# A three-layer graph network and three more behind it: the outer part written anew

## The chip, the cores and the metric

The kernel runs on one core of a Trainium2 chip. Its metric is the device time of one execution in microseconds (us), lower is better. PE is the matmul engine, DVE the vector engine, ACT the scalar (activation) engine, POOL the general one, SP the queue that starts most transfers.

## The reference

64 graphs of 128 nodes with 256 features pass through four small graph networks. After each, the input of that network is added and a layer norm without gain follows. Cut to what matters:

```python
def net0(x, adj):                       # three layers
    for l in range(3):
        scores = leaky(x @ a_i + (x @ a_j).T + b, 0.2)
        attn = softmax(where(adj | eye, scores, -inf))
        h = norm(x + attn @ x) * g1 + beta1
        x = norm(h + gelu(h @ W1 + b1) @ W2 + b2) * g2 + beta2
    return x
def net1(x, adj):                       # "front"
    Wh = x @ W
    e = leaky(Wh @ a1 + (Wh @ a2).T, 0.2)
    p = softmax(where(adj > 0, e, -9e15))
    p = where(p < sixteenth_largest(p), 0, p)
    return elu(p @ Wh)
def net2(x, graph):                     # "mid": graph holds labels
    return x + x @ (W_0 + W_1).T + sum_j bias[graph[:, :, j]]
def net3(x, adj):                       # "back"
    h = x @ W.T + b
    p = softmax(where(adj == 0, -inf, (h @ attn) @ h.T))
    return elu(p @ h)
x = norm(x + net0(x, adj)); x = norm(x + net1(x, adj))
x = norm(x + net2(x, adj)); x = norm(x + net3(x, adj))
```

## The kernel before, in words

Everything works on groups of four graphs, of which there are 16 (`NG`). `first_network` runs 48 software-pipelined steps, 16 groups for each of three layers. The features of all groups stay in SBUF in `xs`. Each engine has its own instruction stream, written out by hand, with semaphores between them. In a step PE multiplies group t (`up`, `down`), while ACT, DVE and POOL prepare groups t+1 and t+2 and finish group t-1: `moments2` and `norm2_end` on DVE and `gain1`, `gain2` (two passes each over 128x1024) on POOL.

`other_networks` is the outer part. It starts when all engines have left the first block. It runs one pipeline of 16 groups over net1 (front, group i+2 in step i), net2 (mid, i+1) and net3 (back, i), plus the first norm (group i+3) and the last one (group i-1). The order inside a step is that of the calls in each engine's `step`. What the names mean:

- `enter` (POOL, L1032) adds the input x to the result of net0, giving `r1`; DVE's `moments`, POOL's `root` (L1017, the power -0.5) and ACT's `normed` make `u1` from it.
- Front: PE turns `u1` (L1154), multiplies it with W (`project`, L1180) and with the two score vectors (`score_columns`, L1191), spreads the column (L1199), DVE builds the scores (`front_scores`) and cuts to the sixteen largest (`largest`), PE turns the probabilities (L1162) and gathers rows of Wh (L1208).
- elu(x) is made as relu(x) + exp(-relu(-x)) - 1: ACT makes `neg` and `pos` (`signs`), then an exponential (`exp_less`); DVE adds the residual and -1 (`less_one`, L1387); POOL adds `pos` (`add_pos`, L1042).
- Mid: DVE compares labels with 16 constants (`hots`, L1333), PE counts them (L1217), multiplies (`mid`, L1228, L1230); DVE adds twice the input (`mid_sum`) into `r3`; DVE's `moments` and `normed` (L1323) make `u3`, which PE turns next (L1154 again).
- Back: PE applies W (`across`, L1239 with `wb`), then the score matrix (L1239 with `wat`), makes the scores (L1260), turns h back (L1249) and gathers (L1208). DVE masks and finds the largest (`back_softmax`).

The line in DVE's stream behind which PE waits once in each step is this one:

```python
normed(b, n3, r3, u3[own], [(bsum, b - 1), (u3_turned, 2 * b - 2)])
```

## Time and profile before

| | |
|---|---|
| median of 3 runs | 1950.55 us (1949.03 to 1954.86) |
| profiled execution, its own time | 1966.57 us |
| its span, first to last instruction | 1964.7 us |
| busy: PE, DVE, ACT, POOL | 1762.6, 1603.7, 1319.2, 873.7 us |
| mean granted clock of PE | 0.93 |
| first network / outer part | up to about 1296 us / from there to the end |

Times of instructions are starts and durations in us on the span's own scale. An instruction's duration overlaps the next one's start a little, so the difference of two starts is the price of what lies between them. A granted clock of 1.00 is 2.4 GHz, one of 0.50 is 1.2 GHz. An fp32 matmul in the source is two matmul instructions in the trace.

### The profile page before, as it was taken

Reading aid. Unit: us, or ns where it says so; the run is one execution under the profiler, and the core shown is the slowest. Engines: PE = TensorE matmul, PEld = TensorE weight load, DVE = VectorE, ACT = ScalarE, POOL = GpSimd, SP = SyncE. Lnnn points to the kernel's source line nnn. Section 1 sums busy time; section 2 is a strip of 40 time slices with the busy share of each in tenths; the row PEclk is TensorE's granted clock in tenths of the full one; section 3 lists DMA queues with packets and bytes.
Section 4 is the critical chain, followed back from the end, with each engine's and each line's share of the span. In section 5 each row is a group of like instructions: output and inputs, shape, how many; then the busy total and the mean of one; then the engine's idle time right before and its main releaser. Section 6 shows DMA issues by size and latency. Waiting matters only on the chain. (4 is left out here: it accounts for less than half of the span.)

```text
span 1964.7 us, 37634 instructions
## 1 busy us (share of the span) xinstructions
PE 1762.6 (90%) x10784; PEld 1254.9 (64%) x10784; DVE 1603.7 (82%) x4592; ACT 1319.2 (67%) x2794; POOL 873.7 (44%) x569
## 2 busy tenths in 40 slices
PE   4798899999999999999999999937899899899884
PEld 4566566667777777777777777625666666666652
DVE  5488888888888888888888888746788878888873
ACT  2586786777777777777777777524467666666764
POOL 2254564555555555555555555432323433433422
PEclk9898999999999999999999999976888888888887
DMA  8201100000000000001000000020100010010000
GB/s 288 74 17 33 32 6 11 5 0 0 0 0 0 0 0 0 0 0 32 0 0 0 0 0 0 1 65 17 33 28 28 27 53 27 27 53 11 11 22 33
DMA packets 49406, 45.84 MB, mean 23 GB/s; under 512 B 2400, under 2 KB 47760, under 8 KB 49360
## 3 DMA queue, kind: packets, MB, share of 16 engines
q1 hardware_dynamic: 48240, 42.52, 6.8%
q0 software_dynamic: 400, 1.97, 0.3%
q10 hardware_dynamic: 720, 0.81, 0.1%
q8 instruction: 20, 0.33, 0.1%
q14 instruction: 26, 0.21, 0.0%
HBM read 36.90 MB, written 8.39 MB: 23 GB/s over the span
## 5 line engine op out<-in xcount | busy, mean ns | idle before, releaser
L537 PE MATMUL bank<-w2h,gt 128*128 (+1 forms) x3072 | 570.7, 274 | 3.0 <-DVE b1c L611 3.0
L524 PE MATMUL bank<-ht,w1h 128*128 128x512 f16 x1536 | 464.2, 384 | 38.3 <-DVE gt L697 37.0
L423 ACT ACTIVATE gt<-bank,b1c 128x512 f16<-128x512 f32 x384 | 262.6, 684 | 293.7 <-PE bank L524 293.1
L537 PE MATMUL bank<-w2l,gt 128*128 (+1 forms) x1536 | 421.2, 274 | 0.0
L697 DVE TENSOR_TENSOR gt<-bank,gt 128x512 f16<-128x512 f32 x384 | 259.8, 687 | 109.8 <-ACT bank L425 109.7
L537 PEld LDWEIGHTS bank<-w2h,gt 128*128 128x128 f16 x3072 | 302.5, 98 | 59.9 <-DVE b1c L611 3.5
L273 POOL TENSOR_TENSOR rstd<-ve,half 128x4 f32<-128x4 f32 x96 | 97.7, 1018 | 513.4 <-DVE ve L662 403.3
L524 PE MATMUL bank<-ht,w1l 128*128 128x512 f16 x768 | 295.2, 384 | 0.0
L425 ACT ACTIVATE bank<-bank,b1c 128x512 f32<-128x512 f32 x384 | 251.1, 654 | 0.0
L524 PEld LDWEIGHTS bank<-ht,w1h 128*128 (+1 forms) x1536 | 147.8, 99 | 151.6 <-issue 47.1
L1017 POOL TENSOR_TENSOR n_rstd<-n_ve,half 128x4 f32<-128x4 f32 x64 | 80.2, 1254 | 367.4 <-DVE n_ve L1314 367.4
L733 DVE TENSOR_SCALAR z<-z,mv,rstd 128x256 f32<-128x256 f32 x192 | 195.5, 1077 | 1.1 <-POOL rstd L273 1.1
L537 PEld LDWEIGHTS bank<-w2l,gt 128*128 128x128 f16 x1536 | 151.2, 98 | 44.1
L628 DVE SCALAR_TENSOR_TENSOR junk<-xs,aw 128x256 f32 (+1 forms) x384 | 158.6, 477 | 0.1
L1154 PE MATMUL bank<-ident,u 128*128 128x128 f32 x384 | 67.0, 332 | 86.9 <-DVE u L1323 60.8
L524 PEld LDWEIGHTS bank<-ht,w1l 128*128 (+1 forms) x768 | 75.9, 99 | 93.0 <-issue 4.2
L291 POOL TENSOR_TENSOR xs<-z,g2b 128x1024 f32 (+1 forms) x48 | 113.0, 2354 | 43.5 <-DVE z L733 43.5
L1154 PEld LDWEIGHTS bank<-ident,u 128*128 128x128 f32 x384 | 55.1, 172 | 104.2 <-DVE u L1323 64.0
L284 POOL TENSOR_TENSOR hb<-hb,betab 128x1024 f32<-128x1024 f32 x48 | 118.3, 2465 | 6.5 <-POOL hb L281 5.2
L281 POOL TENSOR_TENSOR hb<-z,g1b 128x1024 f32<-128x1024 f32 x48 | 112.9, 2352 | 17.8 <-PE bank L503 17.0
L294 POOL TENSOR_TENSOR xs<-xs,beta2b (+1 forms) x48 | 112.9, 2352 | 6.9 <-POOL xs L291 5.7
L408 ACT ACTIVATE z<-z,drop,rstd 128x256 f32<-128x256 f32 x192 | 99.6, 590 | 20.2 <-DVE drop L684 20.2
(180 smaller groups left out, 3583.7 us busy)
## 6 DMA issues: line engine op xcount, KB each, us to landing
xs<-in_x SPq DMA_DIRECT2D x16, 512.0 KB, 4.2
xin<-in_x SPq DMA_DIRECT2D x16, 512.0 KB, 4.2
out<-y SPq DMA_DIRECT2D x16, 512.0 KB, 3.3
adji<-in_adj SPq DMA_DIRECT2D x28, 256.0 KB, 3.3
xin<-in_L_gnn_W SPq DMA_DIRECT2D x8, 512.0 KB, 3.6
gt<-in_L_gnn_W SPq DMA_DIRECT2D x2, 1024.0 KB, 18.1
z<-in_adj SPq DMA_DIRECT2D x4, 256.0 KB, 8.6
hb<-in_L_gnn_W SPq DMA_DIRECT2D x1, 1024.0 KB, 9.0
```

What stands on the lines that cost most here:

```text
L281: eng.tensor_tensor(out=hb[:, own, :, :], in0=z[:, :, :], in1=wide(g1b, l), op=ALU.mult)\
L284: eng.tensor_tensor(out=hb[:, own, :, :], in0=hb[:, own, :, :], in1=wide(betab, l), op=ALU.add)\
L291: eng.tensor_tensor(out=xs[:, slot, :, :], in0=z2[:, :, :], in1=wide(g2b, l), op=ALU.mult)\
L294: eng.tensor_tensor(out=xs[:, slot, :, :], in0=xs[:, slot, :, :], in1=wide(beta2b, l), op=ALU.add)\
L423: eng.activation(gt[:, 0, m, :], hid[HID[m]][:, :], ACT.Gelu, scale=1.0 / WS, bias=b1c[:, l, m:m + 1]).then_inc(gh_done, 1)
L425: eng.activation(hid[HID[m]][:, :], hid[HID[m]][:, :], ACT.Gelu, scale=1.0 / WS, bias=b1c[:, l, m:m + 1]).then_inc(gelu_done, 1)
L524: ins = eng.matmul(hid[HID[m]][:, :], w[:, l, k, m * 128:(m + 1) * 128], ht[own][:, a, k, :], start=(n == 0), stop=(n == 3 * KD - 1))
L537: ins = eng.matmul(pair(ff, g), gt[:, a, k, g * N:(g + 1) * N], w[:, l, k, :], start=(k == 0 and a == 0 and w is w2h and g % 2 == 0), stop ...
L628: eng.scalar_tensor_tensor(out=junk[:, a, :], in0=xs[:, slot, g, :], scalar=1.0, in1=aw[:, l, a * D:(a + 1) * D], op0=ALU.mult, op1=ALU.mu ...
L697: eng.tensor_tensor(out=gt[:, 1, m, :], in0=hid[HID[m]][:, :], in1=gt[:, 0, m, :], op=ALU.subtract)\
L733: ins = eng.tensor_scalar(z2[:, g, :], z2[:, g, :], mv2[:, g, 0:1], rstd2[:, g:g + 1], ALU.subtract, ALU.mult)
L1154: ins = eng.transpose(banks[k][:, g * N:(g + 1) * N], src[:, g, k * 128:(k + 1) * 128], ident[:, :])
```

## The change

The first network gets the first norm: for the last layer POOL's steps have `enter` (now in place in `xs`) and `root3`, DVE's have `moments3`, ACT's have `norm3`, and the order of `gain1` and `gain2` and the place of `norm2_end` are swapped; one step more at the end on POOL and DVE, two or three on ACT. In the outer part:

- Front: the score vectors are folded with W once, and DVE multiplies rows of `xs` with them (`cols`, eight instructions a step), as the first network does. PE gathers rows of `xs` with the probabilities first (`gather_across`, its result is already turned), then projects. The first turn of `u1` and `score_columns` are gone. The leaky relu is a relu on ACT (`bend`) and one DVE pass.
- Masks: POOL makes them from the adjacency (`mark`), and PE adds them in PSUM through an identity matmul (`spread`, `back_scores`).
- Mid: twice the input is folded into the weights, so that the residual is in PSUM, and the moments and `normed` of n3 read PSUM.
- Back: W, the score matrix and W again are multiplied once in a set-up into `mq`; a step has one product with `mq` (`queries`), one with W (`values`) and no turn back.
- elu(x) is relu(x) + min(exp(x), 1) - 1: ACT makes exp straight from PSUM (`grown`) and relu (`kept`), DVE adds the residual with the minimum (`capped`); the -1 falls out in the norm that follows. 
- The loops of the outer part are written out. Steps now go from -2 to 17. In step i front is group i+1 (its scores i+2), mid and the first half of back are group i, the second half of back is group i-1, and the last norm is of group i-2.

```diff
...
+            def enter(s, b):
...
+                    eng.tensor_tensor(out=xs[:, slot, :, :], in0=xs[:, slot, :, :], in1=xin[:, b, :, :], op=ALU.add)\
+                       .then_inc(entered, 1)
...
+                if ends:
+                    enter(t - 2, own)
                 if there(t - 1):
                     root(var2_ready, rstd2_ready, ve2, rstd2, t - 1)
-                if there(t + 1):
-                    gain1(t + 1, layer(t + 1), 1 - own)
-                if there(t - 1):
-                    gain2(t - 1, layer(t - 1))
+                if ends:
+                    if there(t - 1):
+                        gain2(t - 1, layer(t - 1))
+                    if there(t + 1):
+                        gain1(t + 1, layer(t + 1), 1 - own)
+                    root3(t - 2)
...
                 gelu(t, l, 0)
...
+                if ends:
+                    norm3(t - 3)
                 gelu(t, l, 1)
...
+                if ends:
+                    norm2_end(t - 1)
                 gelu_low(t, 3)
                 gelu_low(t, 4)
-                norm2_end(t - 1)
+                if ends:
+                    moments3(t - 2)
+                else:
+                    norm2_end(t - 1)
                 head_low(t + 1, 1 - own)
...
+            def mark(s, b):
...
+                    eng.tensor_scalar(mk[:, s & 3, :, :], adji[:, b, :, :], 0.0, -3e38, ALU.is_equal, ALU.mult)\
+                       .then_inc(mk_ready, 1)
...
             def step(i, own):
                 root(n3, i)
+                root(n4, i - 2, shift=True)
+                mark(i + 3, 1 - own)
+                name_labels(i + 3, 1 - own)
                 add_pos(i + 1, r2, fsum, posf, fpos, u2_raw)
-                enter(i + 3, 1 - own)
                 add_pos(i - 1, y[1 - own], bsum, posb, bpos, y_raw)
                 root(n2, i + 1)
-                root(n1, i + 3, shift=True)
-                root(n4, i - 1, shift=True)
...
+            def grown(s, banks, agg_ready, ri, ri_ready, e, e_ready, e_read):
...
+                        ins = eng.activation(e[:, g, :], pair(banks, g), ACT.Exp, scale=ri[:, g:g + 1])
...
+            def kept(s, banks, ri, pos, pos_ready, pos_read):
...
-                        eng.activation(neg[:, g, :], pair(banks, g), ACT.Relu, scale=ri_less[:, g:g + 1])\
-                           .then_inc(neg_ready, 1)
...
                         ins = eng.activation(pos[:, g, :], pair(banks, g), ACT.Relu, scale=ri[:, g:g + 1])
...
-                    eng.activation(flat(neg), flat(neg), ACT.Exp, scale=-1.0).then_inc(expn, 1)
...
+            def spread(s):
...
+                        eng.transpose(fs[:, g * N:(g + 1) * N], ec[:, G + g:G + g + 1].to_broadcast([128, 128]),
+                                      ident[:, :])
+                        ins = eng.matmul(fs[:, g * N:(g + 1) * N], identb[:, :], mk[:, s & 3, g, :],
+                                         start=False, stop=True, skip_group_check=True)
...
+            def gather_across(s):
...
+                            ins = eng.matmul(fa[k][:, g * N:(g + 1) * N], xs[:, s, g, k * 128:(k + 1) * 128],
+                                             ptf[:, g, :], start=True, stop=True)
...
+            def queries(s):
...
+                            ins = eng.matmul(mc[o][:, :], mq[:, k, o * 128:(o + 1) * 128], u3t[:, k, :],
+                                             start=(k == 0), stop=(k == KD - 1))
...
+            def values(s):
...
+                            eng.matmul(pair(bb, g), u3t[:, k, g * N:(g + 1) * N], wb[:, k, :],
+                                       start=(k == 0), stop=False)
+                        ins = eng.matmul(pair(bb, g), onesb[:, :], b3m[:, :], start=False, stop=True)
...
-                    eng.scalar_tensor_tensor(out=flat(dst), in0=flat(neg), scalar=-1.0, in1=flat(base),
-                                             op0=ALU.add, op1=ALU.add).then_inc(sum_ready, 1)
...
+                    eng.scalar_tensor_tensor(out=flat(dst), in0=flat(e), scalar=1.0, in1=flat(base),
+                                             op0=ALU.min, op1=ALU.add).then_inc(sum_ready, 1)
...
             def step(i, own):
...
+                back_max(i - 1)
+                largest(i + 1)
+                back_recip(i - 1)
+                moments(i, n3, lambda g: pair(mc, g), mout, per=2)
+                moments(i - 2, n4, lambda g: y[own][:, g, :], y_raw, shared=True)
+                normed(i, n3, lambda g: pair(mc, g), u3[own], [(u3_turned, 2 * (i - 1))])
+                cols(i + 2)
+                capped(i - 1, eb, bexpd, u3[1 - own], y[1 - own], bsum,
+                       [(out_done[1 - own], ((i - 1) >> 1) * 16)])
+                capped(i + 1, ef, fexpd, xs[:, i + 1, :, :] if there(i + 1) else None, r2, fsum)
+                for part in range(3):
+                    hots(i + 1, part)
+                front_scores(i + 2)
+                moments(i + 1, n2, lambda g: r2[:, g, :], u2_raw)
+                hots(i + 1, 3)
+                normed(i + 1, n2, lambda g: r2[:, g, :], r2)
...
```

**PE, outer part, from the gather of one step to the first product of back.** Before (here `u_1` is what n3's `normed` made), and after (there it is `u_0`):

```order
L1208 MATMUL bank<-hh,ptb 128x256 x2
L1180 MATMUL bank<-wf,u1t 128x256 x8
L1154 MATMUL bank<-ident,u_1 128x128 x8
L1191 MATMUL bank<-wa,u1t 128x2 x8
L1239 MATMUL bank<-u3t,wb 128x512 x2
L1199 MATMUL bank<-ident,ec 128x128 x4
```

```order
L1274 MATMUL bank<-ptf,xs 128x128 x8
L1252 MATMUL bank<-identb,lab 128x128 x4
L1294 MATMUL bank<-hh,ptb 128x256 x4
L1284 MATMUL bank<-wf,aggt 128x256 x8
L1235 MATMUL bank<-ident,u_0 128x128 x8
L1328 MATMUL bank<-u3t,mq 128x512 x4
```

The 16 tiny products of L1191 are gone, the gather stands ahead of the projection, and the products of back are 4 calls instead of 8.

**DVE, outer part, one step from `normed` of n3 to its end.** Before, with `hot` the label comparisons, and after:

```order
L1387 SCALAR_TENSOR_TENSOR r<-negf,u_1 128x1024
L1333 TENSOR_SCALAR hot<-labt 128x512 x4
L1323 TENSOR_SCALAR u_0<-r,n_mv,n_rstd 128x256 x4
L1333 TENSOR_SCALAR hot<-labt 128x512 x8
L1387 SCALAR_TENSOR_TENSOR y<-negb,u_1 128x1024
L1333 TENSOR_SCALAR hot<-labt 128x512 x4
```

```order
L1436 TENSOR_SCALAR u_1<-bank,n_mv,n_rstd 128x256 x4
L1456 SCALAR_TENSOR_TENSOR junk,ec<-xs,war 128x256 x8
L1502 SCALAR_TENSOR_TENSOR y<-eb,u_0 128x1024
L1502 SCALAR_TENSOR_TENSOR r<-ef,xs 128x1024
L1446 TENSOR_SCALAR hot<-labt 128x512 x12
L1466 SCALAR_TENSOR_TENSOR vf<-bank,vf 128x512
L1470 TENSOR_REDUCE nmf<-vf 128x4
L1446 TENSOR_SCALAR hot<-labt 128x512 x4
L1436 TENSOR_SCALAR r<-r,n_mv,n_rstd 128x256 x4
```

`normed` of n3 now reads a PSUM bank, and twelve label comparisons stand together, directly behind the front's `r`. The moments of n2 stand between the last two groups of `hot` and the scores; they are left out here.

**POOL, outer part, from n3's root to that of n2 in one step.** Before and after:

```order
L1017 TENSOR_TENSOR n_rstd<-n_ve,half 128x4
L1042 TENSOR_TENSOR r<-r,posf 128x1024
L1032 TENSOR_TENSOR r<-xin,xs 128x1024
L1036 COPY lab<-adji 128x512
L1042 TENSOR_TENSOR y<-y,posb 128x1024
L1017 TENSOR_TENSOR n_rstd<-n_ve,half 128x4
```

```order
L1091 TENSOR_TENSOR n_rstd<-n_ve,half 128x4
L1095 TENSOR_TENSOR n_shift<-n_drop,n_rstd 128x4
L1102 TENSOR_SCALAR mk<-adji 128x512
L1109 CAST lab<-adji 128x512
L1115 TENSOR_TENSOR r<-r,posf 128x1024
L1115 TENSOR_TENSOR y<-y,posb 128x1024
L1087 TENSOR_SCALAR n_ve<-n_mv 128x4
```

The wide add of `enter` (L1032) has left, `mark` has come, and the two adds of `pos` stand back to back.

## Rows read from the trace of the kernel before

**Rows 1.** The page, its first line.
```profile
span 1964.7 us, 37634 instructions
```

**Rows 2.** Windows; columns: stretch, length, busy time of PE, PEld, DVE, ACT, POOL, granted clock.
```profile
100.00:1280.00 1180.00, 1148.91 (x7806) 811.13 (x7804) 1037.57 (x2782) 877.22 (x1731) 617.10 (x342) 0.99 0.02 6
1604.70:1642.40 37.70, 33.58 (x164) 24.36 (x164) 31.82 (x103) 24.56 (x61) 14.21 (x12) 0.86 0.11 35
1604.70:1613.30 8.60, 8.56 (x28) 6.42 (x29) 6.24 (x24) 3.33 (x7) 4.08 (x2) 0.50 0.01 4
```

**Rows 3.** Timeline of PE, one steady step; columns: start, duration, line, operation, count, idle before.
```profile
1604.74 1.97 PE L1154 MATMUL bank<-ident,u 128*128 128x128 f32 x8 [3.36 <-DVE u L1323]
...
1616.04 1.05 PE L1217 MATMUL bank<-hot,pick 128*32 128x512 bf16 x16
1617.02 3.70 PE L1239 MATMUL bank<-hht,wat 128*128 128x512 f32 x8
1620.56 1.04 PE L1154 MATMUL bank<-ident,u 128*128 128x128 f32 x8
1621.50 2.02 PE L1260 MATMUL bank<-hht,hat 128*128 128x128 f32 x16
...
1624.92 1.97 PE L1208 MATMUL bank<-wh,ptf 128*128 128x256 f32 x8
1626.73 1.03 PE L1228 MATMUL bank<-wm,u2t 128*128 128x256 f32 x4
...
1631.07 1.03 PE L1208 MATMUL bank<-hh,ptb 128*128 128x256 f32 x4
...
1635.14 3.72 PE L1180 MATMUL bank<-wf,u1t 128*128 128x256 f32 x16 [0.37 <-ACT u1t L1066]
1642.40 1.97 PE L1154 MATMUL bank<-ident,u 128*128 128x128 f32 x8 [3.54 <-DVE u L1323]
```

**Rows 4.** Timeline of PE, the same place in three other steps.
```profile
1379.03 1.97 PE L1154 MATMUL bank<-ident,u 128*128 128x128 f32 x8 [4.34 <-DVE u L1323]
...
1865.20 1.09 PE L1154 MATMUL bank<-ident,u 128*128 128x128 f32 x8 [1.05 <-DVE u L1323]
...
1924.97 1.97 PE L1154 MATMUL bank<-ident,u 128*128 128x128 f32 x8 [4.48 <-DVE u L1323]
```

**Rows 5.** Timeline of DVE and POOL while the pipeline fills.
```profile
1338.24 8.05 DVE L1333 TENSOR_SCALAR hot<-labt 128x512 bf16<-128x512 bf16 x16
1338.40 2.34 POOL L1042 TENSOR_TENSOR r<-r,posf 128x1024 f32<-128x1024 f32 x1 [7.51 <-DVE r L1387]
...
1340.70 2.39 POOL L1032 TENSOR_TENSOR r<-xin,xs 128x1024 f32<-128x1024 f32 x1
```

**Rows 6.** Timeline of DVE in the step of rows 3.
```profile
1599.04 5.64 DVE L1323 TENSOR_SCALAR u<-r,n_mv,n_rstd 128x256 f32<-128x256 f32 x4 [0.21 <-POOL n_rstd L1017]
1604.60 1.70 DVE L1333 TENSOR_SCALAR hot<-labt 128x512 bf16<-128x512 bf16 x8
1606.22 1.21 DVE L1387 SCALAR_TENSOR_TENSOR y<-negb,u 128x1024 f32<-128x1024 f32 x1
...
1617.20 1.38 DVE L1323 TENSOR_SCALAR u<-r,n_mv,n_rstd 128x256 f32<-128x256 f32 x4
...
1632.08 0.89 DVE L1306 BATCH_NORM_STATS2 n_st<-r 128x6 f32<-128x256 f32 x2
...
1634.29 0.15 DVE L1314 TENSOR_SCALAR n_ve<-n_mv 128x1 f32<-128x1 f32 x1
```

**Rows 7.** Timeline of ACT in the same step.
```profile
1624.74 1.08 ACT L1066 ACTIVATE hh<-bank 128x512 f32<-128x512 f32 x2
...
1627.23 0.47 ACT L1092 ACTIVATE negf<-bank,rif_less 128x256 f32<-128x256 f32 x1
```

**Rows 8.** Timeline of POOL at the end of the first network.
```profile
1288.52 1.02 POOL L273 TENSOR_TENSOR rstd<-ve,half 128x4 f32<-128x4 f32 x1 [8.24 <-DVE ve L727]
...
1293.45 2.34 POOL L294 TENSOR_TENSOR xs<-xs,beta2b 128x1024 f32<-128x1024 f32 x1
```

More of the change, by code:

```diff
@@ L17 @@
 STEPS = L * NG
+LAST = STEPS - NG
 EPS = 1e-5
@@ L741, in _, with step @@
             low_halves()
-            def step(t, own):
+            def step(t, own, ends=False):
                 if isinstance(t, int) and t > 0:
@@ L942, in other_networks, with steps @@
         block = ctx.enter_context(nc.Block())
[L944 to L953 removed]
+        def steps(step, first=-3):
+            for i in range(first, NG + 2):
                 step(i, i % 2)
         def there(s):
[L957 removed]
+            return 0 <= s < NG
         @block.sync
@@ L1074, in one_out, with bend, exps @@
                     eng.activation(dst, src, ACT.Copy).then_inc(done, 1)
-            def exps(s, vt, nm, rs, scores_ready, done):
+            def bend(s):
+                if there(s):
+                    eng.wait_ge(fspread, s + 1)
+                    eng.wait_ge(si_ready, s + 1)
+                    wait(eng, fturn, s)
+                    for g in range(G):
+                        ins = eng.activation(vf[:, g, :], fs[:, g * N:(g + 1) * N], ACT.Relu, bias=si[:, g:g + 1],
+                                             scale=1.0 - SLOPE)
+                    ins.then_inc(fbent, 1)
+            def exps(s, src, dst, nm, rs, scores_ready, done):
                 if there(s):
@@ new lines, in step @@
+            def step(i, own):
+                turn_features(i, r2, n2.done, fa, u2_turned)
+                count(i)
+                if i == 0:
+                    eng.wait_ge(wm_ready, 1)
+                    eng.wait_ge(bias_ready, 1)
+                mid(i)
+                turn_probs(i + 1, vf, ftop, fs, fturn, fchain, i + 2)
+                turn_probs(i - 1, vb, bexp, bs, bturn, bexp, i)
+                gather_across(i + 1)
+                turn_labels(i + 1, 1 - own)
+                gather(i - 1)
+                project(i + 1)
+                turn_features(i, u3[own], n3.done, mc, u3_turned)
+                spread(i + 2)
+                if i == 0:
+                    eng.wait_ge(mq_done, 1)
+                    eng.wait_ge(b3_ready, 1)
+                queries(i)
+                values(i)
+                back_scores(i)
@@ L1471, in layer @@
+            eng.wait_ge(war_done, 1)
+            middle()
+            back()
+            steps(step, first=-2)
 def layer(s):
```

654 lines of the change are left out of this document (342 added, 312 removed).

## The prediction

> **What bounds the kernel now.** I read the windows first. Between 100 and 1280 us PE is busy for 1148.9 of 1180 us at a granted clock of 0.99 [rows 2]: the first network is PE's, 24.8 us a step, and hides whatever the others do. The outer part is different: a step takes 37.7 us, PE is busy for 33.6 of them, and the mean clock is 0.86 [rows 2]. The timeline of PE says why. It stands still once a step, 3.36 us at 1604.74 and 3.54 at 1642.40, each time for DVE's `normed` of n3 [rows 3], and behind the wait it runs at 1.2 GHz: the window from 1604.7 to 1613.3 has a clock of 0.50 over 8.6 us [rows 2], and eight turns take 1.97 us there and 1.04 at 1620.56 [rows 3]. So a step is 37.7 = 3.4 of waiting + some 4.3 of half clock (half of 8.6) + about 30 of real PE work. DVE is late because its four passes take 5.64 us, where the four at 1617.20 take 1.38 [rows 6]. The reason: sixteen label comparisons, 1.70 for eight when undisturbed [rows 6], take 8.05 us [rows 5] while POOL runs two wide adds of 2.34 and 2.39 right behind each other. DVE's fast SBUF passes stand still for the whole of an add; one gets through between the two. The step that starts at 1865.20 has a wait of only 1.05 us, and its turns take 1.09: no fall of the clock [rows 4]. POOL has no group left to `enter` there.
>
> **What the change does to PE's work.** Prices are differences of starts [rows 3]: eight turns 0.94, the count 0.98, four products of 512 in fp32 (eight in the trace) 3.54, sixteen trace products of 128 2.06, eight of 256 1.81, `mid` 4.34 less four turns 0.47, so 3.87, and `project` 3.5. Gone are a turn (0.94), the sixteen tiny products of L1191 (at most the 2.06 of L1260) and the turn back (0.94). The two products with `wb` and `wat` (7.1) become `queries` (3.54) and `values` (3.87, priced as `mid`): +0.3. New are eight bf16 mask products (0.8, half of L1260's sixteen at most), and `gather_across` is sixteen of 128 for eight of 256: +0.25. From about 30 (in which small waits are) that leaves some 27 us at full clock.
>
> **What it does to the loop.** That isn't the step's length, since PE takes `r` of n2 first in a step, and DVE makes it last. I follow that loop from the moment that DVE has it (0). After a wait PE is at half clock for 8.6 us: turn 1.9, count 2.0, ACT's copy of the count 0.6 (1.08 for two copies) [rows 7], then `mid` from 4.5, of which 2.05 us' worth is done at 8.6 and the rest at 10.4. Turns of both probabilities 0.94, a copy 0.2 beyond them, `gather_across` 2.06, labels 0.65, `gather` 1.81, `project` 3.5: 19.6. ACT's last two exponentials (0.36 pitch at most 0.47 each) [rows 7]: 20.4. `capped` 1.15 (1.21) [rows 6]: 21.6. Twelve comparisons 2.55: 24.1. ACT has by then copied `u3t` and made `pos`, 2.5 us behind its exponentials, at 22.9; so POOL's two adds start in the middle of the comparisons, as they do in the fill [rows 5], and cost 4.7: 28.8. Two 512-wide passes for the scores 1.4, moments 2.1 (1632.08 to 1634.29) [rows 6], POOL's root with the added small passes 1.5 (1.02) [rows 8], `normed` 1.4: **35.2 us**. PE is through with its own step (turn, `spread`, `queries` 3.54, `values` 3.9, `back_scores` 2.5 behind 19.6) at 31.6, so it waits 3.6 us, as long as now, and the half clock is there again. The step sustains itself at 35.2 and is only 2.4 us shorter than now.
>
> What is hidden: `largest` and both moments of n3 and n4 end before `turn u3` at 19.6, with 4 us in hand; `normed` of n3 reads PSUM, has no wide add beside it, and isn't late any more. `cols` (eight passes, a third of 1.21 each, 2.8) ends near 18.5 and `capped` of back at 19.6, 0.8 before the front's exponentials: cover for `mark` of that length, no more. ACT was busy for 24.6 of 37.7 us [rows 2] and loses a norm, two exponentials of 1024 and two copies while it gains `bend`.
>
> `mark` has no row. I bound it by nothing and by half a wide add, 1.2 us, and take 0.7, which the cover hides; 1.2 costs 0.4 a step if it stops `cols`, 6 us in all.
>
> The Trainium skill, "SBUF — State Buffer", section "SBUF: two separate sides", says that the port pair of DVE and POOL is an exclusive lock for a whole instruction, and that DVE passes with two SBUF inputs take it as well. On the first half the trace agrees (8.05 us) [rows 5]. By the second `mark` and the label copy behind it would both stop `cols`; an estimate by that rule is 0.7 us a step and 1932 in the end.
>
> **First network.** Each of its last 16 steps gets a POOL add (2.34), moments (2.1) on DVE and a norm (about 2) on ACT. ACT is busy 877 of 1180 us, DVE 1037 and POOL 617 [rows 2], so each has 3 to 11 us idle in a step; and `norm2_end` now runs ahead of POOL's wide passes and loses its stop. I take 0; the bounds are -0.5 and +1 a step (-8, +16). Its tail gets longer: behind the last wide pass at 1293.45 [rows 8] come root, add 2.3, moments 2.1, root 1.7 and norm 2.0, so the outer part starts 10 us later, near 1306.5.
>
> **The sum.** Set-up to the first `cols` 20 (same transfers, two more chains of products), its scores and exponentials 9, then one front with nothing beside it 30, and 19.6 to PE's first turn of `u3`: 1385, against 1379.0 now [rows 4]. Then 14 steps of 35.2, 493. The last one has no new scores and, PE having less to do, reaches its turn sooner: 26.5. From there to the end: back 12, exponentials to `pos` 8, add, moments, root, norm 8, store 3.5: 31.6 (now 39.8 from 1924.97) [rows 4]. Together 1936 for the span, 1964.7 now [rows 1], 28.7 less. The profiled execution took 1966.57, 1.9 more than its span, and 16 more than the median of the runs; I take the 28.7 off the median: **1922 us**, 1.5% faster. What a measurement of this kernel can tell from no change is about 0.3%, 6 us.
>
> **Rivals.**
> - *The comparisons get through* (a). If DVE's short passes hold POOL off, or `pos` comes 1.3 us later, 4.7 and then the half clock (4.1, mid ends at 6.4) go; the loop is 26.4 and PE's own work with its small waits the bound, 28 us a step. 15 steps of -7.2: 1922 - 108 = 1814. For it: the eight comparisons at 1604.60 show no stop. Against it: the same two adds in the same place stopped them in the fill [rows 5]. 14%.
> - *Stopped, but the clock holds* (b). 31.1 us a step, 1922 - 62 = 1860. For it: 1865.20 kept its clock. Against: that wait was 1.05, and I get 3.6 where 3.36 was enough [rows 3, 4]; a mixture of steps lands here too. 14%.
> - *Half clock for longer* (c), the slower side. PE now stands 0.6 us for the copied count inside the slow stretch; if the stretch grows for it, each microsecond past 8.6 costs 0.5 a step up to `project`. It decides above 13.2 us (2.3 a step more eats the whole gain); at 15 us it is 3.2 x 15 = 48: 1970. Against: no such row in the steady steps, PE's work behind the wait is dense there too. 15%.
> - *Norm not absorbed* (d): +1 us in 16 steps, 1938; inside my own range.
>
> The Trainium skill, "TensorE: Matmul & The Clock Gate", section "HAM oscillation", warns that gaps between bursts bring the half clock back each time. The trace agrees [rows 3, 4]; by it alone (b) would be left out.
>
> **How the numbers follow.** 57% for 1922, whose own range is 1903 (half clock 2 us shorter, first network better) to 1945 (`mark`, the norm, fill 8 us more). To hold 8 in 10 the range leaves out most of (a) and the upper half of (c): 1838 to 1960. Faster by over 0.3% (below 1944.7): nearly all of 57, and (a), (b): 0.80. Within: some of the first and of (c): 0.06. Slower (above 1956.4): 0.14.
>
> **What would show it.** Steps of 35 us between PE's turns of `u3`; a wait of 3 to 4 us before L1235 on `r`, released by DVE L1436, with a clock of 0.50 behind it; L1446 (twelve) near 7 us beside L1115; no wait for `u_` of n3; L1456 without idle behind it; first network within 8 us up to 1280. I am wrong if the comparisons aren't stopped, if the clock stays at 1.00, or if another queue, ACT's `kept` ahead of `bend` above all, holds the scores.

## The result, and the profile after

| | before | after |
|---|---|---|
| median of 4 runs | 1952.7 us (1949.0 to 1958.8) | 1831.2 us (1826.4 to 1846.0) |
| profiled execution, its own time | 1966.57 us | 1829.35 us |
| span | 1964.7 us | 1827.4 us |
| ratio, after to before | | 0.9374, 95% interval 0.9333 to 0.9415 |

6.3% faster, where 1.5% was forecast; 1831 lies below the range given. The page of the changed kernel, its first line, and its windows with the columns of [rows 2], for the first network and for one steady step of the outer part, from one turn of `r` to the next:

```profile
span 1827.4 us, 36201 instructions
```

```profile
100.00:1280.00 1180.00, 1139.10 (x7818) 806.56 (x7818) 1047.81 (x2899) 903.80 (x1786) 673.72 (x410) 1.00 0.04 12
1473.96:1502.13 28.17, 25.90 (x161) 20.14 (x161) 24.57 (x95) 19.65 (x54) 13.45 (x12) 1.00 0.10 29
```

The step is 28.17 us, not 35.2, and the clock is 1.00 through it. Timeline of PE in one steady step, with the columns of [rows 3]:

```profile
1445.78 1.09 PE L1235 MATMUL bank<-ident,r 128*128 128x128 f32 x8 [0.84 <-DVE r L1436]
...
1448.65 1.10 PE L1316 MATMUL bank<-wm,u2t 128*128 128x256 f32 x4 [0.79 <-ACT cnt L1147]
...
1453.91 2.05 PE L1274 MATMUL bank<-ptf,xs 128*128 128x128 f32 x16 [0.25 <-ACT ptf L1147]
...
1461.25 1.04 PE L1235 MATMUL bank<-ident,u 128*128 128x128 f32 x8
...
1463.32 3.70 PE L1328 MATMUL bank<-u3t,mq 128*128 128x512 f32 x8 [0.36 <-ACT u3t L1139]
...
1473.96 1.09 PE L1235 MATMUL bank<-ident,r 128*128 128x128 f32 x8 [0.87 <-DVE r L1436]
```

The wait stands where the prediction put it, at the turn of `r`, but it is 0.87 us long instead of 3.6. The reason is on DVE and POOL. First the fill, then the steady step:

```profile
1349.94 4.66 DVE L1446 TENSOR_SCALAR hot<-labt 128x512 bf16<-128x512 bf16 x12
...
1461.51 1.22 DVE L1502 SCALAR_TENSOR_TENSOR y<-eb,u 128x1024 f32<-128x1024 f32 x1
1462.65 1.22 DVE L1502 SCALAR_TENSOR_TENSOR r<-ef,xs 128x1024 f32<-128x1024 f32 x1
1463.79 2.51 DVE L1446 TENSOR_SCALAR hot<-labt 128x512 bf16<-128x512 bf16 x12
1467.25 0.69 DVE L1466 SCALAR_TENSOR_TENSOR vf<-bank,vf 128x512 f32<-128x512 f32 x1 [0.95 <-ACT vf L1155]
...
1472.52 1.38 DVE L1436 TENSOR_SCALAR r<-r,n_mv,n_rstd 128x256 f32<-128x256 f32 x4 [0.93 <-POOL n_rstd L1091]
```

```profile
1350.37 2.46 POOL L1115 TENSOR_TENSOR r<-r,posf 128x1024 f32<-128x1024 f32 x1 [5.93 <-ACT posf L1182]
...
1464.88 3.63 POOL L1115 TENSOR_TENSOR r<-r,posf 128x1024 f32<-128x1024 f32 x1 [3.77 <-ACT posf L1182]
1468.47 2.37 POOL L1115 TENSOR_TENSOR y<-y,posb 128x1024 f32<-128x1024 f32 x1
```

In the fill the add takes 2.46 us and the comparisons 4.66: the add got in between two of them and stopped the next. In the steady step the comparisons take 2.51, and the add takes 3.63, 1.3 more than an add needs: it was kept out and had to stand until they were through. In all 15 steps behind the fill it is kept out, for 1.0 to 1.3 us. ("Let in" and "kept out" are used in this sense from here on; a row is a run of DVE passes with no gap between them.)

Where the 137.3 us between the two spans lie (from the first product with `w2h` of the network's 13th step on):

| stretch | before | after | change | predicted change |
|---|---|---|---|---|
| to the 13th step | 410.0 | 397.7 | -12.3 | 0 |
| to the network's last product | 875.2 | 886.8 | +11.6 | 0 |
| to PE's first turn of `u3` | 93.8 | 92.8 | -1.0 | +6.0 |
| 15 steps, to its last turn | 545.9 | 418.3 | -127.6 | -26.4 |
| to the end | 39.8 | 31.8 | -8.0 | -8.2 |

The first line is chance: among the kernels here that share this part, the 13th step starts anywhere between 393 and 412 us, and the difference arises in the first eight steps. The profiled execution of before lies 14 us over its median, which fits that. The fourth line is the miss, the second a smaller one that the first hid (a step here runs from the first product with `w2h` to the next step's).

### The profile page after: what moved, and what is told of

Read it like the earlier page. It is cut to its first block and busy times, and to the rows that moved or that the text cites. A ratio compares the mean times of both kernels' runs of the same rounds, so it can differ in the third digit from the quotient of the medians.

```text
span 1827.4 us, 36201 instructions
## 1 busy us (share of the span) xinstructions
PE 1629.7 (89%) x10748; PEld 1184.8 (65%) x10748; DVE 1506.0 (82%) x4605; ACT 1271.5 (70%) x2749; POOL 926.8 (51%) x650
## 5 line engine op out<-in xcount | busy, mean ns | idle before, releaser
L690 DVE SCALAR_TENSOR_TENSOR junk<-xs,aw 128x256 f32 (+1 forms) x384 | 172.5, 512 | 0.0
L812 DVE TENSOR_SCALAR z<-z,mv,rstd 128x256 f32<-128x256 f32 x192 | 158.8, 887 | 3.4 <-POOL rstd L289 3.4
L307 POOL TENSOR_TENSOR xs<-z,g2b 128x1024 f32<-128x1024 f32 (+1 forms) x48 | 113.1, 2355 | 52.7 <-DVE z L812 52.7
L310 POOL TENSOR_TENSOR xs<-xs,beta2b 128x1024 f32<-128x1024 f32 (+1 forms) x48 | 112.9, 2351 | 5.7 <-POOL xs L307 3.5
L1087 POOL TENSOR_SCALAR n_ve<-n_mv 128x4 f32<-128x4 f32 x48 | 14.1, 295 | 188.3 <-DVE n_mv L1428 188.3
L734 DVE SCALAR_TENSOR_TENSOR z<-bank,rinv,xs 128x256 f32<-128x256 f32 x192 | 79.6, 477 | 27.6 <-POOL hb L300 14.8
L554 PE MATMUL bank<-xs,pts 128*128 (+1 forms) x384 | 93.4, 387 | 0.7 <-ACT pts L448 0.7
```

The lines of the kernel that those rows point to most:

```text
L307: eng.tensor_tensor(out=xs[:, slot, :, :], in0=z2[:, :, :], in1=wide(g2b, l), op=ALU.mult)\
L310: eng.tensor_tensor(out=xs[:, slot, :, :], in0=xs[:, slot, :, :], in1=wide(beta2b, l), op=ALU.add)\
L690: eng.scalar_tensor_tensor(out=junk[:, a, :], in0=xs[:, slot, g, :], scalar=1.0, in1=aw[:, l, a * D:(a + 1) * D], op0=ALU.mult, op1=ALU.mu ...
L812: ins = eng.tensor_scalar(z2[:, g, :], z2[:, g, :], mv2[:, g, 0:1], rstd2[:, g:g + 1], ALU.subtract, ALU.mult)
```

## The experiments

"Steps" are the outer part's steady steps. The ratio is to before, with its interval; "one" is a single time.

| run | steps, us | time, us | ratio |
|---|---|---|---|
| b_hold | 33.5 | 1893.7 | 0.9667 (0.9619 to 0.9714) |
| a_late | 28.2 to 34.6 | 1866.6, one | |
| a_phase | 28.1 or 34.3 | 1900.5, one | |
| a_one | 34.2 | 1899.0 | 0.9732 (0.9700 to 0.9765) |
| a_one_held | 28.4 | 1840.9 | 0.9431 (0.9371 to 0.9490) |
| a_stop | 34.1 | 1921.5 | 0.9807 (0.9744 to 0.9869) |
| a_pphase | 28.2 to 28.5 | 1839.9, one | |
| a_border | 31.0 to 34.7 | 1921.9, one | |
| a_resid | 34.1 | 1917.1 | 0.9809 (0.9764 to 0.9855) |
| a_net | 28.2 | 1843.3 | 0.9431 (0.9392 to 0.9470) |
| a_enter | 28.2 | 1858.3 | 0.9510 (0.9460 to 0.9560) |
| a_enter2 | 28.2 | 1828.9 | 0.9330 (0.9282 to 0.9378) |
| a_bend | 28.2 | 1829.2 | 0.9376 (0.9339 to 0.9414) |
| a_best2 | 27.6 | 1817.7 | 0.9300 (0.9234 to 0.9367) |

### Was the reading of before right?

**b_hold**, on the kernel before:

```diff
                 root(n3, i)
+                if there(i):
+                    eng.wait_ge(n3.done, i + 1)
                 add_pos(i + 1, r2, fsum, posf, fpos, u2_raw)
```

> The kernel before, with one wait more: POOL starts its two wide adds of a step (the front's r and enter) only when normed of n3 is through. Nothing else changes. Theory S (the step of before is long because these adds stop normed, PE then waits 3.4 us and runs 8.6 us at half clock): normed takes about 1.4 us for 5.64, PE's wait at the turn of u3 goes from 3.4 to near nothing, the clock stays at 1.00, and a step takes about 30 us for 37.7, so some 15 x 7.5 = 110 us less and 1840 in all, which is nearly all that the whole change gave. Rival W (another wait takes its place, since the adds and with them the moments of n2 come 1.6 us later): PE waits behind the turn of n2 for 2 us or more, steps stay above 34, and the time is above 1900.

Timeline of DVE, POOL and PE in a steady step:

```profile
1621.29 1.38 DVE L1325 TENSOR_SCALAR u<-r,n_mv,n_rstd 128x256 f32<-128x256 f32 x4 [0.22 <-POOL n_rstd L1017]
1622.59 1.70 DVE L1335 TENSOR_SCALAR hot<-labt 128x512 bf16<-128x512 bf16 x8
1624.20 1.22 DVE L1389 SCALAR_TENSOR_TENSOR y<-negb,u 128x1024 f32<-128x1024 f32 x1
1625.34 0.89 DVE L1335 TENSOR_SCALAR hot<-labt 128x512 bf16<-128x512 bf16 x4
...
1622.75 5.69 POOL L1042 TENSOR_TENSOR r<-r,posf 128x1024 f32<-128x1024 f32 x1 [1.59 <-DVE u L1325]
...
1637.21 1.94 PE L1156 MATMUL bank<-ident,u 128*128 128x128 f32 x8 [2.45 <-DVE u L1325]
```

Both theories were half right. `normed` takes 1.38 for 5.64, PE's wait at the turn of `u3` is gone, and a step falls from 37.7 to 33.5. But the held add comes 0.16 us behind the first of eight comparisons and is kept out for 3.3 us (5.69 for 2.35), through these, `y` and four more; the moments of n2 come late, and PE waits 2.3 to 2.8 us at the turn of n2. One wait line gives half of what the whole change gave; the account of before holds.

### Stopped or not: one clearing

**a_phase** and **a_one** put clearings (a memset of a single column, which moves the next start by 8 ns) on DVE ahead of the row of comparisons; **a_one_held** has POOL wait as well:

```diff
# a_phase: range(max(0, i - 1)) instead of one
+                if there(i + 1):
+                    eng.memset(slack[:, 0:1], 0.0)
                 for part in range(3):
                     hots(i + 1, part)
# a_one_held, POOL
+                if there(i + 1):
+                    eng.wait_ge(hot_ready, 4 * (i + 1) + 3)
                 add_pos(i + 1, r2, fsum, posf, fpos, u2_raw)
```

> The changed kernel, in which DVE clears i-1 single columns ahead of the comparisons of step i, 0 to 14 of them, so that POOL's add of r meets the row of comparisons at another place in every step (now it always comes 1.1 us behind the first). Theory R (which of the two engines has to wait is settled by who comes first: comparisons that already run back to back keep POOL out to their end): in all steps where at least one comparison runs when the add arrives POOL's add takes 2.35 us plus the rest of the comparisons, and they take 2.5 us; only where the add comes ahead of the first are they stopped. Rival G (an add that arrives early among them gets in between two, as it did in the fill of both kernels, and one that arrives late does not): the earlier the add meets them, the more steps show comparisons of 4.7 us or more; a border at some count of comparisons.

> The changed kernel with one single-column clearing by DVE (8 ns) ahead of the twelve comparisons of every step; nothing else. In the run with a growing number of clearings the adds stopped the comparisons in the steps with one to eleven of them, and did not where there was none. Theory T (a few ns in the meeting of the two engines settle who waits): in all or nearly all steady steps the comparisons take 6.8 us for 2.5, PE's wait is 4 us for 0.87, the clock falls behind it, a step takes about 34.2 us for 28.2, and the time is 1831 + 14 x 6.1 = about 1916. Rival V (what did it there was something else that differed from step to step): the comparisons take 2.5 us and the time is that of the changed kernel, 1831 within 15.

> The same clearing, and POOL waits for the twelve comparisons before it starts the first of its two adds. Theory H (the whole 6 us come from the stop, and to hold POOL back costs nothing, since an add that arrives among the comparisons has to wait for their end anyway): comparisons 2.5 us, steps of 28.1 to 28.3 us, the time of the changed kernel, 1831 within 15. Rival K (the add starts later than by chance now, since a semaphore lies between, and the moments of n2 behind it come later): steps of 28.5 or more.

a_one, timelines of DVE, POOL and PE, and its windows:

```profile
1508.72 6.63 DVE L1448 TENSOR_SCALAR hot<-labt 128x512 bf16<-128x512 bf16 x11
...
1509.61 2.42 POOL L1117 TENSOR_TENSOR r<-r,posf 128x1024 f32<-128x1024 f32 x1 [3.77 <-ACT posf L1184]
1511.98 2.40 POOL L1117 TENSOR_TENSOR y<-y,posb 128x1024 f32<-128x1024 f32 x1
...
1521.88 1.20 PE L1237 MATMUL bank<-ident,r 128*128 128x128 f32 x8 [4.06 <-DVE r L1438]
```

```profile
1521.88:1556.09 34.21, 28.75 (x160) 21.44 (x161) 28.80 (x96) 19.85 (x54) 12.26 (x12) 0.90 0.08 23
1521.88:1529.00 7.12, 6.33 (x32) 3.85 (x33) 4.70 (x25) 3.13 (x11) 0.00 (x0) 0.56 0.00 0
```

Eight nanoseconds turn the step from 28.17 to 34.21 us, in 11 of the 15 steps behind the fill. In the other four, two at either end, the add comes 1.40 us behind the first comparison and is kept out, clearing or not; so T is right, but the time is 1899 us and not 1916. In the eleven the add meets the row where it does without the clearing, 1.09 us behind its first comparison, but goes in at once (2.42 us), and two comparisons stand for the two adds. Of the 6.04 us, 3.2 are PE's longer wait (4.06 for 0.86) and 2.85 are the clock: PE is busy for 28.75 instead of 25.90 with the same work. In a_phase 11 steps did this, those with 1 to 11 clearings. The two with 12 and 13 did not; there the add came 1.20 us behind the first comparison instead of 0.95 to 1.11. Theory R is out, and what rival G expected is there, a border with the early arrivals let in. a_one_held shows no stop and steps of 28.40: the 6 us come from the stop alone, and to rule it out costs 0.23 us a step, less than what rival K feared and more than H's nothing.

**a_stop** makes the prediction's case outright:

```diff
+                if there(i + 1):
+                    eng.wait_ge(fpos, i + 2)
+                    for c in range(6):
+                        eng.memset(slack[:, c:c + 1], 0.0)
                 for part in range(3):
```

> The changed kernel, in which DVE waits for the front's posf and clears six single columns before it starts the twelve comparisons, so that POOL's wide add stands ahead of them instead of arriving among them. It makes the case on which the prediction rested. Theory P (the prediction's own account: an add that has started stops the comparisons for its whole length, 4.7 us for the two, and PE's longer wait then costs half clock): comparisons 7 us for 2.5, start 1.3 us later, PE's wait for r above 5 us, clock 0.50 behind it, step 36 to 38 us for 28.2, in all 1950 to 1975. Rival O (comparisons hold POOL off also when they come second, or overlap with it): twelve comparisons stay near 2.5 us, the step grows only by the later start, about 0.4 to 1.3 us, 1837 to 1850.

```profile
1519.91 0.10 DVE L1532 MEMSET slack<- 128x1 f32 x6 [0.93 <-ACT posf L1184]
1519.97 6.84 DVE L1448 TENSOR_SCALAR hot<-labt 128x512 bf16<-128x512 bf16 x12
...
1519.99 2.48 POOL L1117 TENSOR_TENSOR r<-r,posf 128x1024 f32<-128x1024 f32 x1 [3.78 <-ACT posf L1184]
```

Comparisons of 6.84 us and a PE wait of 5.13 are theory P's; steps of 34.1 and 1921 us are less than its 36 and 1950. It had added the late start and a full 4.3 us for the clock; the start is hidden in the 0.95 that DVE waits for the scores anyway, and the clock costs 1.7.

### Where in the row POOL arrives

**a_pphase** leaves DVE alone and has POOL clear i-1 columns ahead of its add; **a_border** has 3(i-1) of them, and ACT makes `posf` ahead of the copies of `u3t`:

```diff
                     eng.wait_ge(pos_ready, s + 1)
+                    for c in range(clear):
+                        eng.memset(slack[:, c:c + 1], 0.0)
# a_border, ACT
+                kept(i + 1, fa, rif, posf, fpos, u2_raw)
                 banks_out(i, mc, u3_turned, lambda k: u3t[:, k, :], u3t_done)
-                kept(i + 1, fa, rif, posf, fpos, u2_raw)
```

> The changed kernel, in which POOL clears i-1 single columns between its waits and the add of r in step i, 0 to 14 of them, while DVE's row of instructions is untouched. So the add meets the same twelve comparisons later and later. Theory F (an open competition at each meeting, settled by the instant of arrival): the steps divide into some with comparisons of 2.5 us and some with 6.8 us, in no simple order; which arrivals lead where is what the run is for. Rival Q (DVE's row decides alone: without a clearing ahead of the comparisons they keep POOL out, whenever it comes): 2.5 us in all steps, steps of 28.2 to 28.5 us.

> The changed kernel, in which ACT makes posf ahead of the copies of u3t, which lets POOL's add of r arrive some 0.95 us earlier, at about 0.15 us behind the start of the comparisons for 1.09, and POOL clears 3(i-1) single columns ahead of the add in step i (about 28 ns each three, as measured), so that the arrival moves back to about 1.2 us from step to step. DVE's row is untouched. Theory Y (young rows let POOL in: in all kernels without a clearing ahead of the row adds that arrived within 0.47 us of its start got in, and those that came 1.09 us or more behind did not): the early steps show comparisons of 6.8 us, the late ones 2.5 us, with one border between 0.47 and 1.09 us. Rival Q (the row decides alone, and the fill differs from the steady steps for another reason): 2.5 us in all steady steps.

One step of each, DVE and POOL; a_pphase:

```profile
1609.03 2.51 DVE L1450 TENSOR_SCALAR hot<-labt 128x512 bf16<-128x512 bf16 x12
...
1610.09 1.53 POOL L1118 MEMSET slack<- 128x1 f32 x7 [3.74 <-ACT posf L1186]
1610.32 3.43 POOL L1119 TENSOR_TENSOR r<-r,posf 128x1024 f32<-128x1024 f32 x1
```

and a_border:

```profile
1656.43 7.29 DVE L1450 TENSOR_SCALAR hot<-labt 128x512 bf16<-128x512 bf16 x12
...
1656.57 0.67 POOL L1118 MEMSET slack<- 128x1 f32 x21 [2.82 <-DVE r L1506]
1657.20 2.39 POOL L1119 TENSOR_TENSOR r<-r,posf 128x1024 f32<-128x1024 f32 x1
```

Through a_pphase POOL comes 1.06 us or more behind the row's start, and all steady steps keep it out, even its tiny clearings (seven of them take 1.53 us); the mixture of theory F does not come. In a_border its first clearing comes 0.14 us behind the start (0.4 in four steps near the ends), and every step lets it in, its clearings and both adds. So Q is out as a rule for all arrivals. Y's forecast for the late steps failed too: the clearings did not move POOL's first arrival, and once they are in, the later add gets in at every place up to 1.74 us. So the run didn't look for the border. What stands is a count: over all steps of the changed kernel's runs without a clearing by DVE ahead of the row, POOL was let in wherever it came within 0.47 us of the first comparison, and kept out wherever it came 1.06 us or more behind it. With such a clearing the border lies between 1.11 and 1.20.

The distance to the first comparison is not the whole rule. In b_hold an add at 0.16 us was kept out, with `normed` of n3 directly ahead of the comparisons; in the fill of the kernel before one at 0.16 us was let in [rows 5]. No run changes what stands ahead of the row and nothing else. Why a row that has run for a while closes up stays open.

**a_resid** undoes one part: the residual of mid is made by DVE in SBUF again.

```diff
-                moments(i, n3, lambda g: pair(mc, g), mout, per=2)
+                mid_sum(i)
+                moments(i, n3, lambda g: r3[:, g, :], r3_ready, per=2)
```

> The changed kernel with one part undone: the residual of mid is not folded into the weights. DVE adds twice the input to the product in two passes into SBUF (2 x 0.7 us), and the moments and normed of n3 read SBUF; normed then takes 1.4 us for 1.9. Theory X (DVE's row is on the path from n3 to r of n2, since it has next to no idle time there): a step gets 0.9 us longer, 29.1, and the time 14 us, about 1845. Rival Y (normed of n3 from SBUF is stopped again by POOL, as it was before the change): normed above 3 us, steps of 30.5 or more, 1865 or more. Rival Z (DVE has that much room): 28.2 to 28.4, 1831 to 1836.

```profile
1520.53 6.84 DVE L1448 TENSOR_SCALAR hot<-labt 128x512 bf16<-128x512 bf16 x12
...
1520.69 2.35 POOL L1117 TENSOR_TENSOR r<-r,posf 128x1024 f32<-128x1024 f32 x1 [2.37 <-DVE r L1504]
```

None of the three. `normed` is not stopped, and DVE's row is 0.9 us later as in X, but that lets the add meet the comparisons 0.16 us behind their start instead of 1.09. It gets in, and the step is 34.1 us. A part worth 0.9 us decides over 6.

### What a wait costs in clock

**a_late** clears a 512-wide row 0 to 7 times (0.53 us each) ahead of `normed` of n2:

```diff
+                    if n is n2 and s > 1:
+                        for c in range((s - 1) // 2):
+                            eng.memset(block_[:, c, :], 0.0)
                     for g in range(G):
```

> The changed kernel, in which DVE clears a 512-wide scratch row 0 to 7 times in front of normed of n2, one time more in every second step (0 in the steps of groups 0 to 2, 7 in that of group 15). It asks which length of PE's wait for the turn of r takes the clock away, and what a late turn costs. The undisturbed wait is 0.87 us. Theory C (clock falls somewhere between a wait of 1.05 and one of 3.36 us, as the traces of before have it, and then costs about 4.3 us a step): up to 2 or 3 clearings each adds only its own length to the step; beyond, a step gets 4 us longer at once and shows 0.50 for 8.6 us behind the wait. Rival N (in the changed kernel the work behind the wait is dense enough to keep the clock): steps grow by the clearings alone, 0.3 to 0.6 us each, and the clock stays at 1.00 throughout.

```profile
1500.42 1.09 PE L1237 MATMUL bank<-ident,r 128*128 128x128 f32 x8 [1.75 <-DVE r L1441]
...
1559.08 1.51 PE L1237 MATMUL bank<-ident,r 128*128 128x128 f32 x8 [2.29 <-DVE r L1441]
...
1621.51 1.97 PE L1237 MATMUL bank<-ident,r 128*128 128x128 f32 x8 [2.84 <-DVE r L1441]
```

```profile
1683.70:1718.28 34.58, 29.80 (x160) 22.38 (x160) 26.80 (x100) 19.76 (x54) 13.45 (x12) 0.87 0.08 23
```

Theory C holds in kind. In a_late, up to a wait of 1.76 us the clock stays; at 2.29 and 2.30 it falls to 0.50 for 3.4 us; at 2.84 in one step of two; at 3.37 once for 10.2 us (that window) and once not; at 3.8 to 4.2 for 6.8. Measured by PE's busy time over the 25.90 us of a step without one, a fall costs 1.3 us (0.50 for 3.4 us), 2.9 (6.8) or 3.9 (10.2). Whether it comes is in part chance, and it is not as even as in the kernel before. With waits of 2.3 to 2.8 the clock fell in 7 steps of b_hold and stayed in 5. In a_border it stayed behind the three turns with waits of 2.3 to 2.6 and fell behind all nine with 2.7 to 3.4. There PE also waits 1.82 us for `u3t` in each step; one of these 13 waits, at 1725.25, was followed by 3.4 us at 0.50.

### The first network's 11.6 us

All of it lies in 11 steps, the 35th to the 45th, those with the extra norm at full load: 25.6 us each (26.0 the first two) for 24.7. Three runs looked for the cause:

```diff
# a_net, ACT
-                if ends:
-                    norm3(t - 3)
                 gelu(t, l, 1)
+                if ends:
+                    norm3(t - 3)
# a_enter, POOL: enter(t - 2) at a step's start becomes, behind root3(t - 2),
+                    enter(t - 1, 1 - own)
# a_enter2: and ahead of that
+                            eng.wait_ge(si_ready, t + 4)
+                            eng.wait_ge(rinv_ready, t + 3)
```

> The changed kernel, in which ACT makes the last layer's extra norm behind the second gelu of a step instead of ahead of it. Steps 35 to 45 of the first network take 25.6 us in the changed kernel and 24.7 in the one before. Theory A (ACT's queue: the norm waits for POOL's root, ends only at 1063.84, and the gelu behind it makes PE wait 1.14 us once a step): that wait goes, these steps take 24.7 us again, and the time falls by 11 us to about 1820. Rival D (it is DVE, which has 2.1 us of moments more and meets one wide add more): the steps stay above 25.3 us, the time within 4 us of the changed kernel's.

> The changed kernel, in which POOL adds the input of a group (enter) at the end of a step of the first network, one step earlier for the group, instead of at a step's start. Moving ACT's norm moved nothing, and in the trace DVE's first column pass (L690) takes 1.60 us for 0.41 beside POOL's add that ends at 1059.1, DVE's z and gt come 1.2 us later, and PE waits 1.14 us for gt. Theory S (that stop is the whole loss of the first network): POOL's wide adds end 2.35 us earlier, the column pass takes 0.41 again, PE's wait goes, steps 35 to 45 take 24.7 us for 25.6, and the time falls by 11 us to about 1820. Rival M (DVE's moments, 2.1 us, are too much by themselves, or the moved add stops other DVE passes instead): steps stay above 25.2 us and the time within 5 us of 1831.

> As the run with the earlier enter, but POOL starts the moved add only when DVE is through with the column passes, their small sum and the reciprocal. In that run the moved add stood over DVE's four-column sum (L695, 2.20 us for 0.23) and the first column pass was stopped again, so that PE waited 3.2 us. Theory S (stops of DVE's SBUF passes by POOL's wide adds are the whole loss of the first network): with the adds out of their way the sum takes 0.23 and the first column pass 0.41, PE's wait goes, steps 35 to 45 take 24.7 us for 25.6, and the time falls by 11 us to about 1820. Rival M (the moved add now meets other passes, or the moments of 2.1 us are too much by themselves): steps above 25.2 us and no gain.

| | step | first column pass on DVE | PE's wait for `gt` |
|---|---|---|---|
| before | 24.57, 24.77 | 0.42 | 0 to 0.3 |
| after | 25.63 | 1.60 | 1.14 |
| a_net | 25.63 | 1.61 | 1.15 |
| a_enter | 28.6, 29.4 | 0.95 or 1.24, and 2.20 for the small sum | 3.18 |
| a_enter2 | 25.02 | 0.99 | 0.53 |

The groups of column passes between 1000 and 1240 us (minimum, median and maximum in ns), of the changed kernel and of a_enter2, and the small sum in a_enter:

```profile
L690 DVE SCALAR_TENSOR_TENSOR junk<-xs,aw x72: 412/416/1618, 1006.5 to 1215.2; 128x256 f32<-128x256 f32 x72
```

```profile
L696 DVE SCALAR_TENSOR_TENSOR junk<-xs,aw x72: 413/414/1006, 1011.5 to 1214.7; 128x256 f32<-128x256 f32 x72
```

```profile
1071.11 2.20 DVE L695 TENSOR_SCALAR si<-sij,ab 128x4 f32<-128x4 f32 x1
```

ACT's place is excluded: moving the norm moved nothing. In a_enter the moved add stood over a sum of four columns. In a_enter2 the first column pass is stopped for 0.61 us less, PE waits 0.61 less, and the step is 0.61 shorter: that much of the loss is POOL's wide add over that pass, one to one. This is half of the stop (0.61 of 1.19) and two thirds of the loss of 0.96 a step. That the rest has the same cause, as S says, is likely but not shown, and the time (1829 for the 1820 expected) does not show even the gain beside the chance of the first eight steps.

### A faster version

**a_bend** moves one call on ACT; **a_best2** adds a_enter2's move and divides the row:

```diff
# both, ACT
+                bend(i + 2)
                 kept(i - 1, bb, rib, posb, bpos, y_raw)
-                bend(i + 2)
# a_best2, DVE: two parts of hots, front_scores, moments of n2, two parts of hots
# a_best2, POOL, ahead of add_pos(i + 1, ...)
+                    eng.wait_ge(hot_ready, 4 * (i + 1) + 2)
```

> The changed kernel, in which ACT makes the bent scores ahead of the relu of back instead of behind it. Nothing is taken away. In the steady step DVE stands 0.95 us for these scores behind the comparisons, and PE stands 0.87 us for r at the end of the chain that this opens. Theory B (that chain is the step's length): DVE's stand goes, PE's wait falls to 0.1 or less, a step takes 27.3 to 27.5 us, and the time falls by 10 to 13 us to about 1819. Rival E (something else arrives just as late, POOL's second add for the back above all, or the comparisons now meet the add otherwise and are stopped): 28.1 us or more, and 34 if they are stopped.

> Three things together on the changed kernel: enter moved as in the run beside it, ACT's bent scores ahead of the relu of back, and the comparisons divided, eight ahead of the scores and eight behind the moments of n2, with POOL's first add held until the first eight are through. What limited the step was POOL's add, which waits for the end of twelve comparisons: it would start 0.7 us earlier and run beside the two passes that read PSUM. Theory B: r of n2 is ready 0.5 to 0.7 us earlier, PE's wait for it goes from 0.87 to 0.2, steps of 27.5 to 27.7 us for 28.2, and with the first network's 11 us the time is 1808 to 1814. Rival G: the last eight comparisons are stopped by POOL's second add and r comes as late as now, steps of 28.2 or more, 1820 and above.

a_bend is rival E's: DVE's stand of 0.95 for the scores is gone, a stand of 0.93 for POOL's `r` has come two passes later, and the step is 28.17 again. POOL in one step of it:

```profile
1496.84 3.63 POOL L1115 TENSOR_TENSOR r<-r,posf 128x1024 f32<-128x1024 f32 x1 [3.77 <-ACT posf L1182]
1500.44 2.35 POOL L1115 TENSOR_TENSOR y<-y,posb 128x1024 f32<-128x1024 f32 x1
1502.76 0.42 POOL L1087 TENSOR_SCALAR n_ve<-n_mv 128x4 f32<-128x4 f32 x1
```

The limit is POOL: its first add waits for the end of all twelve comparisons, the second follows without a gap, and the root, for which DVE then stands 0.93 us, comes behind both. a_best2, DVE and POOL in a steady step, and its window:

```profile
1566.06 1.70 DVE L1454 TENSOR_SCALAR hot<-labt 128x512 bf16<-128x512 bf16 x8
1568.06 0.69 DVE L1474 SCALAR_TENSOR_TENSOR vf<-bank,vf 128x512 f32<-128x512 f32 x1 [0.30 <-ACT vf L1163]
...
1572.27 1.82 DVE L1454 TENSOR_SCALAR hot<-labt 128x512 bf16<-128x512 bf16 x8
...
1567.85 2.36 POOL L1121 TENSOR_TENSOR r<-r,posf 128x1024 f32<-128x1024 f32 x1 [4.47 <-DVE hot L1454]
```

```profile
1548.11:1575.71 27.60, 25.95 (x162) 20.05 (x161) 24.73 (x94) 19.66 (x54) 12.18 (x12) 1.00 0.10 29
```

The add starts 1.8 us behind the row's start and runs beside the two passes for the scores. PE has no wait for `r` left, a step takes 27.60 us, and PE is busy for 25.95 of them. 1817.7 us (1816.3 to 1834.7) is 13.5 below the changed kernel, though above the 1808 to 1814 expected; the steps account for 14 x 0.57 = 8 in the outer part and 9 x 0.6 = 5 in the first network.

## Why the prediction missed

- **The step that failed** is this one: "so POOL's two adds start in the middle of the comparisons, as they do in the fill, and cost 4.7: 28.8". The adds do start there, 1.09 us behind the first comparison where the sum had 1.3. But the comparisons lose 0 in the changed kernel's steady steps, because they keep the add out, and 4.3 us in a_one, where it is let in. Everything behind it in the sum (PE's wait of 3.6, the half clock, 35.2) hangs on it: with the stop present a step is 34.2, without it 28.17.
- **What spoke against it in the profile of before** was a row of its steady steps, for POOL's add of `y`, beside the last four comparisons of the row, which had been running for 2.9 us with `y` between:

```profile
1607.35 0.89 DVE L1333 TENSOR_SCALAR hot<-labt 128x512 bf16<-128x512 bf16 x4
...
1607.51 2.94 POOL L1042 TENSOR_TENSOR y<-y,posb 128x1024 f32<-128x1024 f32 x1 [3.30 <-DVE y L1387]
```

  2.94 for 2.34: kept out, in all 14 steps in which it meets them. The prediction rested on one meeting in the fill [rows 5] and made it the rule.
- **Rival (a)** named the mechanism and the size: "If DVE's short passes hold POOL off", 28 us a step, 1814. It had 14%. For it stood comparisons without a stop, beside which no wide add ran (1604.60); the row above would have been the stronger argument.
- **PE's work and the half clock of before**: 27 us at full clock for 30 was forecast. The prediction took the slow stretch as 8.6 us, the length of its window; the trace has 0.50 for 1.0 us longer:

```profile
1604.70:1614.30 9.60, 9.56 (x33) 7.39 (x34) 6.24 (x24) 4.01 (x8) 4.08 (x2) 0.50 0.11 39
```

  So the half clock cost 4.8 us a step, not 4.3, and the work of before is 33.58 less 4.8, so 28.8. b_hold, which does the same work, bears this out: PE is busy for 28.83 us in a step at a clock of 1.00 (1402.88 to 1436.10). After the change it is 25.90. Of the 9.53 us between 37.70 and 28.17, 2.9 are work, 4.8 the half clock and 1.85 shorter waits.
- **The loop without a stop** was put at 26.4, and PE's own work made the bound of 28. It is the loop, at 28.17: its `r` comes 0.87 late. Up to the start of the comparisons the sum was right to 0.5 us (18.0, where it had 21.6 less 4.1 for the clock). Behind their end it had 3.5 for scores and moments; what stands there is POOL, whose two adds, 4.7 us together, end at 1470.8 and come ahead of the root. ACT's late scores cost nothing, as a_bend shows. That 28 came out for 28.17 is therefore partly luck.
- **First network**: taken as 0 with a bound of +1 us a step. It is +1.0 in 11 steps, 11.6 us, so that bound and rival (d) were right in size; the three idle shares of the engines said nothing, since the loss is a meeting of two instructions.
- **Fill and tail**: 92.8 us from the network's last product for 99.8 forecast, and 31.8 for 31.6. The changes without a price of their own (`mark` and the label copy, beside each of which one column pass takes 0.82 us instead of 0.41, and the mask products) stayed in their bounds.
- **The sum**: 1922, less 101.2 in the steps, plus 11.6 - 7.0 + 0.2, gives 1825.6; the 5.6 to the median of 1831.2 are inside what the first eight steps scatter.
- **The Trainium skill**, "SBUF — State Buffer", section "SBUF: two separate sides", says that the one that starts first has the ports for a whole instruction. The runs agree for an add that is in. For a row of short passes they say more: at 1464.88 the add had six comparisons ahead of it that began later, and all six went first. By that sentence alone the forecast would have been the same 35.2.
- **Rivals (b) and (c)** did not occur; in no run did half clock last over 10.2 us behind the wait of a steady step.

## What to carry to other kernels

Where DVE's fast passes and POOL's wide ones meet on SBUF, look up every such meeting in the steady steps before pricing one, and count both outcomes: the same pair of instructions cost 0 or 6 us a step here. Where an order is settled by nanoseconds, settle it with a wait (0.23 us a step here), and put POOL's wide pass beside DVE passes that read PSUM. A small part taken out or added shifts the meeting: measure it together with the rest, and read steps rather than totals when the set-up scatters by more than the part is worth.

## What the runs showed that was not expected

- One DVE clearing of 8 ns ahead of twelve comparisons costs 6.04 us a step (a_one, 28.17 to 34.21) where the add comes about 1.1 us behind the first of them.
- In the changed kernel twelve comparisons that had run for 1.06 us or more kept POOL out to their end, clearings of one column too, and let it in within 0.47 us of their start. In b_hold it was kept out for 3.3 us though it came 0.16 us behind the first comparison.
- A DVE pass of four columns (0.23 us) can stand 2.20 us behind a wide add (a_enter).
- PE's clock stayed at 2.4 GHz behind waits up to 1.76 us in the steady steps, and behind waits of 1.8 to 3.4 us it fell in some steps and not in others of the same kernel, for 3.4 to 10.2 us.
